# A mixture-of-experts and cross-attention kernel: the first attention and the router in one walk

## The chip, the cores and the metric

The kernel runs on one core of a Trainium2 chip. The metric is the time of one launch in microseconds on the device; the median of three runs is quoted. The engines are named as in the profile: PE is TensorE (PEld its weight loads), DVE is VectorE, ACT is ScalarE, POOL is GpSimd, SP is SyncE, which here only issues transfers. A "q" behind the name means that engine's instruction queue.

## The reference, cut to what matters

`x` and `ctx_1024` are 16 x 128 x 256, float32: 16 tiles of 128 tokens by 256 channels. Four residual layers follow each other. The change touches the first and the beginning of the second.

```python
def reference(x, ctx_1024, ...):
    # layer 0, one causal head of 256; every batch entry is one tile
    h = _layernorm(x)
    q, k, v = h @ w_q, ctx_1024 @ w_k, ctx_1024 @ w_v
    scores = where(causal, q @ k.T / sqrt(256), -inf)
    x = x + softmax(scores) @ v
    # layer 0, mixture of 8 experts, two for each token
    h = _layernorm(x)
    topk_scores, topk_idx = top_k(h @ gate_w.T, 2)
    probs = softmax(topk_scores)
    x = x + sum_over_two(probs * (silu(h @ w1) * (h @ w2)) @ w3)
    # layer 1: attention with 16 heads of 16, then a feed-forward with
    # activations and weights rounded to 8-bit steps
    x = x + _L1_xattn(ctx_1024, _layernorm(x), ctx_1024, ...)
    x = x + _L1_ffn(_layernorm(x), ...)
    return x

def _layernorm(x, eps=1e-05):
    return (x - mean(x)) / sqrt(var(x) + eps)
```

## The kernel before

Tokens stay in SBUF as `xs`, 16 tiles of 128 x 256. Every engine has a program of its own, in one block each; they are held together by semaphores alone, written by hand. A helper `steps(eng, count, stages)` walks over tiles: `stages` is a list of (ahead, function), and in step t each function is called, in the order of the list, for tile t + ahead. The middle of a walk is a hardware loop over two tiles. So the order of the list is the order in which an engine meets its work, and an engine waits in that order.

**Start.** SP loads the three weight matrices of the first attention, then x in four quarters, then the experts' weights. ScalarE issues six small loads. POOL builds constants. TensorE multiplies two weight matrices into one (`m0`, line 617), and two small ones (line 619). VectorE takes the statistics of all 16 tiles (line 1193) and works out all 16 reciprocal roots at once (`rstds`, lines 1151 to 1170), for which ScalarE takes the square root (`roots`, line 939) with a table load ahead of it and behind it.

**The attention walk** (`steps` over 16 tiles in each engine). VectorE: `[(4, a_norm), (0, a_finish), (2, a_v_low), (2, a_mask), (2, weights_low)]`. TensorE: `[(0, attend), (2, projections), (1, prob_transpose), (3, transposes), (2, scores)]`. ScalarE: `[(1, exps), (2, qk_copy), (2, v_copy), (1, pt_copy), (3, transposed), (2, weights_high)]`. `a_finish` divides by the sum of probabilities, adds to x and takes the statistics for the next norm; `attend` (line 663) of the next tile waits for these statistics, as both use bank 1 of PSUM.

Beside the attention, one piece of the experts' weights comes in at each step, 128 x 1536 float32: SP loads it into one of two places of `raw` (line 359), ScalarE writes its high half in float16 (`weights_high`, line 975, times 64), and VectorE the low half, which is the rest of `raw * 64` less the high half (`weights_low`, line 1232). The contexts of the tiles come in over POOL's queue (line 456).

**The router walk** starts when all 16 tiles are finished. VectorE works out the 16 reciprocal roots as at the start, ScalarE switches tables twice, TensorE multiplies ten times for nothing (`idle_products`, line 609). Then for each tile: VectorE normalises (`b_norm`, line 1184), ScalarE writes the high half in float16 (`b_high`, line 986), VectorE the low half (`b_low`, line 1250), TensorE transposes (line 677), ScalarE copies (line 989), TensorE multiplies once for nothing and then with the router's matrix (line 686), VectorE copies 8 scores (line 1246). SP stores each tile's two halves to DRAM as `rows_kept`. Then comes the arithmetic of the two best experts, the placing of tokens, and the experts' walk over 39 tiles.

The three reciprocal roots of layer norms in layer 0 and before the last layer go over `rstds`. The norm before the second attention has another form: per tile, an aggregate on VectorE (line 1439), an addition and a power of minus one half on POOL (lines 577 and 580).

## Time and profile before

| | us |
|---|---|
| median of three runs | 546.05 |
| lowest, highest | 544.83, 546.38 |
| the profiled execution | 544.7 |
| its span, from the first to the last instruction | 543.0 |

| engine | busy us | share of the span |
|---|---|---|
| PE | 439.0 | 81% |
| PEld | 351.5 | 65% |
| DVE | 444.0 | 82% |
| ACT | 315.4 | 58% |
| POOL | 247.5 | 46% |

Durations come from the profiled execution; a time of launch is 1.7 us longer than its span. An engine's busy share is a mean over stages that have different limits, so a change in one stage is to be read from that stage: the stretch of time that it fills and the waits within it. In a row of the timeline the first number is the start in us from the span's beginning, the second how long it took; "x8" says that eight instructions are merged in the row; the bracket gives idle time of the engine before it and what ended it. An instruction's duration runs into that of the next on its engine by about 0.1 us, so that the distance between starts is the better measure of what one costs.

### The profile page before, as it was taken

Reading aid. Unit: us, or ns where it says so; the run is one execution under the profiler, and the core shown is the slowest. Engines: PE = TensorE matmul, PEld = TensorE weight load, DVE = VectorE, ACT = ScalarE, POOL = GpSimd, SP = SyncE. Lnnn points to the kernel's source line nnn. Section 1 sums busy time; section 2 is a strip of 40 time slices with the busy share of each in tenths; the row PEclk is TensorE's granted clock in tenths of the full one; section 3 lists DMA queues with packets and bytes.
Section 4 is the critical chain, followed back from the end, with each engine's and each line's share of the span. In section 5 each row is a group of like instructions: output and inputs, shape, how many; then the busy total and the mean of one; then the engine's idle time right before and its main releaser. Section 6 shows DMA issues by size and latency. Waiting matters only on the chain.

```text
span 543.0 us, 14351 instructions
## 1 busy us (share of the span) xinstructions
PE 439.0 (81%) x5032; PEld 351.5 (65%) x5032; DVE 444.0 (82%) x1000; ACT 315.4 (58%) x775; POOL 247.5 (46%) x402
## 2 busy tenths in 40 slices
PE   3487877875799999999999856988888982877693
PEld 2477776452699999999998743767767761332341
DVE  2488888678699998998899634899999987999893
ACT  1477777555243554445445343899999996365650
POOL 6011110000468666766666368488888841000054
PEclk9999999785899999999999995899999997799987
DMA  7365553133122223212312169300000000000012
GB/s 237 118 210 201 206 197 135 50 107 54 41 52 68 63 69 106 65 61 64 116 59 58 50 148 150 63 21 20 20 19 13 17 2 1 1 0 0 1 63 94
DMA packets 27570, 40.99 MB, mean 75 GB/s; under 512 B 5552, under 2 KB 22224, under 8 KB 27536
## 3 DMA queue, kind: packets, MB, share of 16 engines
q1 hardware_dynamic: 19088, 24.99, 14.4%
q0 software_dynamic: 7680, 15.51, 11.2%
q8 instruction: 14, 0.23, 0.2%
q10 hardware_dynamic: 768, 0.09, 0.1%
q14 instruction: 20, 0.16, 0.1%
HBM read 31.26 MB, written 9.32 MB: 75 GB/s over the span
## 4 chain that ended last, share of the span: by engine, by line
PE 40%; DVE 22%; ACT 16%; issue 12%; DMA 5%; DVEq 2%; POOL 1%; SPq 1%; ACTq 1%; POOLq 0%
PE ps L731 18%; PE ps L742 7%; ACT region_w L1072 5%; ACT region_w L1081 3%; DVE nm L1446 2%; ACT region_w L975 2%; PE ps L609 2%; DMA xs<-in_x 2%; DVE region_w L1550 2%; PE ps L635 2%; DVE region_w L1572 2%; PE ps L640 1%; DVE region_w L1453 1%; PE ps L720 1%; ACT region_w L1065 1%
## 5 line engine op out<-in xcount | busy, mean ns | idle before, releaser
L731 PE MATMUL ps<-region_r,region_x 128*128 128x128 f16 x1872 | 112.2, 220 | 3.6 <-DVE region_x L1360 2.0
L731 PEld LDWEIGHTS ps<-region_r,region_x 128*128 128x128 f16 x1872 | 108.8, 99 | 5.5 <-issue 2.7
L1072 ACT ACTIVATE region_w<-ps,nm 128x128 f32<-128x128 f32 x256 | 77.3, 435 | 6.9 <-DVE nm L1446 6.9
L491 POOL DMA_INDIRECT planes<-region_r,dest_i x39 | 48.4, 1241 | 44.5 <-DVE region_r L1353 44.5
L1010 ACT ACTIVATE region_r<-ps 128x512 f32<-128x512 f32 x39 | 23.3, 597 | 75.6 <-PE ps L731 75.6
L742 PE MATMUL ps<-region_r 128*128 128x256 f16 x468 | 58.7, 276 | 2.2 <-DVE region_r L1347 2.2
L484 POOL DMA_INDIRECT xg_row<-rows_kept,source_i x39 | 39.7, 1017 | 32.3 <-DVE source_i L1319 16.3
L1453 DVE TENSOR_TENSOR region_w<-ps,region_w 128x512 f16<-128x512 f32 x64 | 43.9, 686 | 6.9 <-ACT region_w L1081 4.6
L742 PEld LDWEIGHTS ps<-region_r 128*128 128x128 f16 x468 | 44.7, 99 | 7.4 <-DVE region_r L1366 2.5
L1446 DVE TENSOR_REDUCE nm<-ps 128x4 f32<-128x512 f32 x64 | 43.5, 681 | 3.8 <-PE ps L813 3.8
L1081 ACT CAST region_w<-ps 128x512 f16<-128x512 f32 x64 | 42.6, 666 | 2.8 <-PE ps L823 2.7
L823 PE MATMUL ps<-ident,region_w 128*128 128x128 f32 x256 | 43.2, 294 | 0.4
L456 POOL DMA_DIRECT2D region_r<-in_ctxT x16 | 11.8, 740 | 64.7 <-PE ps L650 64.7
L843 PEld LDWEIGHTS ps<-region_w 128*128 128x128 f16 x768 | 27.2, 96 | 19.0 <-DVE region_w L1453 11.0
L609 PE MATMUL ps<-wguT,ident_b 128*128 128x512 bf16 (+1 forms) x115 | 31.4, 366 | 9.8 <-DVE zam L1510 7.9
L520 POOL TENSOR_TENSOR region_w<-region_w,parity 128x256 f16<-128x256 f16 x64 | 38.1, 625 | 1.3
L843 PE MATMUL ps<-region_w 128*128 128x17 f16 x768 | 29.2, 171 | 11.6 <-DVE region_w L1453 11.6
L1342 DVE SCALAR_TENSOR_TENSOR region_r<-ps,region_r 128x512 f32<-128x512 f32 x39 | 26.9, 690 | 13.7 <-ACT region_r L1010 12.9
L823 PEld LDWEIGHTS ps<-ident,region_w 128*128 128x128 f32 x256 | 28.2, 145 | 9.3 <-issue 6.5
L1014 ACT CAST region_r<-region_r 128x512 f16<-128x512 f32 x39 | 24.1, 619 | 16.0 <-DVE region_r L1342 16.0
L1232 DVE SCALAR_TENSOR_TENSOR region_w<-region_x,region_w 128x1536 f32 (+1 forms) x16 | 28.1, 1758 | 6.2 <-ACT region_w L975 6.2
L813 PE MATMUL ps<-region_w 32*128 32x256 f16 x384 | 28.4, 283 | 0.9 <-DVE region_w L1458 0.9
(244 smaller groups left out, 1010.5 us busy)
## 6 DMA issues: line engine op xcount, KB each, us to landing
region_x<-in_experts SPq DMA_DIRECT2D x16, 768.0 KB, 4.4
xs<-in_x SPq DMA_DIRECT2D x4, 512.0 KB, 9.1
region_r<-in_ctxT POOLq DMA_DIRECT2D x16, 128.0 KB, 3.4
rows_kept<-region_x SPq DMA_DIRECT2D x16, 128.0 KB, 2.3
region_w<-in_ctxT SPq DMA_DIRECT2D x16, 128.0 KB, 2.1
out_x<-region_r SPq DMA_DIRECT2D x16, 128.0 KB, 1.7
xs<-planes POOLq DMA_DIRECT2D x2, 768.0 KB, 10.7
region_x<-planes SPq DMA_DIRECT2D x4, 256.0 KB, 4.1
```

The source lines that it names most:

```text
L484: pool.indirect_dma_start(out=xg_row[:, n % 2, :], in_=rows_kept[:, :], out_offset=None, in_offset=bass.IndirectOffsetOnAxis(ap=source_i[: ...
L491: pool.indirect_dma_start(out=planes[:, :], in_=y_out[:, n % 2, :], in_offset=None, out_offset=bass.IndirectOffsetOnAxis(ap=dest_i[:, n:n ...
L520: ins = nc.gpsimd.tensor_tensor(to[:, k.p, :, par, :], khl[k.p][:, n, :, :], parity[:, par:par + 1].unsqueeze(2).to_broadcast([P, DC, P]), ...
L609: mm(out, unit[weights.dtype][:, :], weights, start=True, stop=True)
L731: last = mm(bank(1 + 2 * k.p + n // HC)[:, n % HC * P:(n % HC + 1) * P], w[:, c, n * P:(n + 1) * P], xgT[:, k.p, (a + c) * P:(a + c + 1) * P],
L742: last = mm(bank(6 + k.p)[:, 0:D], a[:, k.p, c * P:(c + 1) * P], w[:, c // 2, c % 2 * D:(c % 2 + 1) * D], start=(m == 0), stop=(m == len(t ...
L823: last = nc.tensor.transpose(bank(2 + s % 2)[:, j * P:(j + 1) * P], pr1[:, s % 2, j * P:(j + 1) * P], ident[:, :])
L843: last = mm(bank(k.p)[:, h * (DH + 1):(h + 1) * (DH + 1)], a[:, s % 2, at:at + P], v[:, k.p, h, :], start=(m == 0), stop=(m == len(terms) ...
L1072: last = act.activation(pr1[:, s % 2, j * P:(j + 1) * P], bank(4 + s)[:, j * P:(j + 1) * P], ACT.Exp, bias=nm1[:, s, j:j + 1])
L1081: act.copy(pTh[:, s % 2, :], bank(2 + s % 2)).then_inc(c_tc, 1)
L1446: nc.vector.tensor_reduce(nm1[:, s, :], b4, axis=AX.X, op=ALU.max, negate=True).then_inc(c_sm, 1)
L1453: tt(pTl[:, s % 2, :], bank(2 + s % 2), pTh[:, s % 2, :], ALU.subtract).then_inc(c_tl, 1)
```

## The change

- A new helper `attention_and_router` drives both walks on each engine. It has no hardware loop; every step is written out. Five steps ahead of tile 0 it begins (`AHEAD`), and in the last four attention steps it calls the router's stages for tiles of its own count (`BESIDE`): router step -3 in attention step 12, -2 and -1 in step 13, 0 to 2 in step 14, 3 to 5 in step 15. Router steps 6 to 15 follow alone.
- Norms of both walks go tile by tile: statistics and aggregate on VectorE, an addition and a power on POOL (`norm_root`; from tile 6 on one call serves two rows at once, tile s + 5 of the first norm and tile s - 1 of the second). `rstds(0)`, `rstds(1)` and ScalarE's two square roots there go.
- `weights_low` on VectorE covers 1280 of 1536 columns and is called for tile s + 1, where it was s + 2. POOL does the other 256 (`weights_rest`, a scaling and a subtraction). `raw` has three places instead of two.
- `b_low` moves from VectorE to POOL.
- SP loads the contexts, which was POOL's; the value weights of the first attention come over ScalarE's queue. Context t + 2 and weights t + 3 alternate in SP's queue.
- The fold products write to bank 5 and stand ahead of the wait for constants. `attend` waits for the finish of the tile before, no longer for its statistics. The ten idle products between the walks go, and the one for each router tile has 256 columns, not 512.
- VectorE's order: mask and maximum are stages of their own, and so are reciprocal, finish and statistics, with other work between them.

```diff
+    AHEAD, NEXT = 5, 6
+    LOW = 1280
+    B_IDLE = 256
+        raw = [stage[:, 0:HALF], region_x[:, T * D - HALF:T * D], region_x[:, T * D - 2 * HALF:T * D - HALF]]
+        BESIDE = {T - 4: (-3,), T - 3: (-2, -1), T - 2: (0, 1, 2), T - 1: (3, 4, 5)}
+        def at_once(step, stages):
+            for ahead, stage_of in stages:
+                t = step + ahead
+                if 0 <= t < T:
+                    stage_of(Tile(t, t % 2, t // 2))
+        def attention_and_router(a_stages, b_stages):
+            for s in range(-AHEAD, T):
+                at_once(s, a_stages)
+                for u in BESIDE.get(s, ()):
+                    at_once(u, b_stages)
+            for u in range(BESIDE[T - 1][-1] + 1, T):
+                at_once(u, b_stages)
...
 SP
-            for dst, src in ((wqT, wq0T), (wkT, wk0T), (wv, wv0)):
+            for dst, src in ((wqT, wq0T), (wkT, wk0T)):
...
+            def load_context(t):
+                at_least(sp, a_s, t - 1)
...
+            def load_weights(t):
+                at_least(sp, w_lo, t - 2)
+                at_least(sp, w_lo_rest, t - 2)
+                sp.dma_start(raw[t % 3], experts[t, :, :]).then_inc(w_in[t % 3], 16)
+            load_x(0)
+            load_context(0)
+            load_context(1)
+            for n in range(3):
+                load_x(n + 1)
+                load_weights(n)
+            for t in range(T):
+                if t + 2 < T:
+                    load_context(t + 2)
+                if t + 3 < T:
+                    load_weights(t + 3)
...
 POOL
-            steps(pool, T, [(2, load_context)])
+            def norm_root(s):
+                row = s + AHEAD
+                some = slice(0 if row < T else 1, 2 if row >= NEXT else 1)
+                if row < T:
+                    pool.wait_ge(a_mv, row + 1)
+                if row >= NEXT:
+                    pool.wait_ge(a_mv2, row - NEXT + 1)
+                nc.gpsimd.tensor_scalar(norm_ve[:, row, some], norm_mv[:, row, some, 1], EPS, None,
+                                        ALU.add).then_inc(norm_v, 1)
+                pool.wait_ge(norm_v, row + 1)
+                nc.gpsimd.tensor_tensor(norm_rs[:, row, some], norm_ve[:, row, some],
+                                        minus_half[:, :].to_broadcast([P, some.stop - some.start]),
+                                        ALU.pow).then_inc(norm_r, 1)
+            def weights_rest(k):
+                rest = raw[k.t % 3][:, LOW:HALF]
+                pool.wait_ge(w_hi, k.t + 1)
+                nc.gpsimd.tensor_scalar(rest, rest, WS, None, ALU.mult).then_inc(pool_step, 1)
+                pool.wait_ge(pool_step, 10 + k.t + 1)
+                nc.gpsimd.tensor_tensor(w_low[:, k.t, LOW:HALF], rest, w_high[:, k.t, LOW:HALF],
+                                        ALU.subtract).then_inc(w_lo_rest, 1)
+            def b_low(k):
+                pool.wait_ge(b_hi, k.t + 1)
+                nc.gpsimd.tensor_tensor(rows[:, k.t, D:2 * D], xn[:, k.p, :], rows[:, k.t, 0:D],
+                                        ALU.subtract).then_inc(b_lo, 1)
+            for s in range(-AHEAD, T):
+                norm_root(s)
+                at_once(s, [(1, weights_rest)])
+                if s == T - 1:
+                    norm_root(T)
+                for u in BESIDE.get(s, ()):
+                    at_once(u, [(2, b_low)])
+            for u in range(BESIDE[T - 1][-1] + 1, T):
+                at_once(u, [(2, b_low)])
...
 TensorE
             def attend(k):
-                at_least(pe, a_fin, k.t)
+                at_least(pe, a_f2, k.t)
...
-            steps(pe, T, [(0, attend), (2, projections), (1, prob_transpose), (3, transposes), (2, scores)])
-            pe.wait_ge(a_fin, T)
-            pe.wait_ge(w_hi, T)
-            idle_products(10, bank(7), expert_row)
             def router(k):
-                idle_products(1, bank(7), expert_row)
+                idle_products(1, bank(6)[:, 0:B_IDLE], expert_row[:, 0:B_IDLE])
...
-            steps(pe, T, [(1, b_transposes), (0, router)])
+            attention_and_router([(0, attend), (2, projections), (1, prob_transpose), (3, transposes), (2, scores)],
+                                 [(0, router), (2, b_transposes)])
...
 ScalarE
-            roots(0)
...
             def b_high(k):
                 act.wait_ge(b_xn, k.t + 1)
+                act.wait_ge(w_lo, min(T, T - 2 + k.t // 4))
+                act.wait_ge(w_lo_rest, min(T, T - 2 + k.t // 4))
                 act.copy(rows[:, k.t, 0:D], xn[:, k.p, :]).then_inc(b_hi, 1)
...
+            attention_and_router([(1, exps), (2, qk_copy), (2, v_copy), (1, pt_copy), (3, transposed),
+                                  (2, weights_high)], [(1, b_turned), (2, b_high)])
...
 VectorE
             def a_norm(k):
                 at_least(dve, a_tr, k.t - 1)
-                normalise(xn[:, k.p, :], k).then_inc(a_xn, 1)
+                dve.wait_ge(norm_r, k.t + 1)
+                ts(xn[:, k.p, :], xs[:, k.t, :], norm_mv[:, k.t, 0, 0:1], norm_rs[:, k.t, 0:1],
+                   ALU.subtract, ALU.mult).then_inc(a_xn, 1)
...
-                stt(w_low[:, k.t, :], raw[:, k.p, :], WS, w_high[:, k.t, :], ALU.mult,
+                stt(w_low[:, k.t, 0:LOW], raw[k.t % 3][:, 0:LOW], WS, w_high[:, k.t, 0:LOW], ALU.mult,
                     ALU.subtract).then_inc(w_lo, 1)
-            steps(dve, T, [(4, a_norm), (0, a_finish), (2, a_v_low), (2, a_mask), (2, weights_low)])
-            rstds(1, a_fin, T)
             def b_norm(k):
                 at_least(dve, b_tr, k.t - 1)
                 at_least(dve, b_lo, k.t - 1)
...
-            steps(dve, T, [(3, b_norm), (2, b_low), (0, b_route)])
+            attention_and_router([(4, a_norm), (0, a_recip), (AHEAD, a_early_stats), (0, a_finish), (1, weights_low),
+                                  (AHEAD, a_early_moments), (2, a_v_low), (0, a_stats), (2, a_mask),
+                                  (0, a_moments), (2, a_max)], [(3, b_norm), (0, b_route)])
```

## Rows read from the trace of the kernel before

**Rows 1.** Windows: stretch, its length, each engine's busy us (instructions), clock, DMA

```profile
29.30:88.00 58.70, 47.41 (x325) 43.30 (x326) 50.27 (x105) 42.85 (x106) 9.36 (x13) 1.00 0.59 204
...
96.10:101.00 4.90, 3.66 (x8) 1.36 (x9) 3.01 (x15) 1.35 (x2) 0.00 (x0) 0.50 0.02 3
101.00:119.30 18.30, 17.63 (x117) 12.91 (x115) 13.48 (x49) 12.29 (x33) 0.00 (x0) 0.96 0.31 106
```

**Rows 2.** Timeline of the start: start us, duration us, instruction

```profile
9.85 1.41 DVE L1193 BATCH_NORM_STATS2 stat<-xs 128x6 f32<-128x256 f32 x4 [9.85 <-DMA xs<-in_x]
...
15.53 1.40 DVE L1193 BATCH_NORM_STATS2 stat<-xs 128x6 f32<-128x256 f32 x4 [0.97 <-DMA xs<-in_x]
...
19.59 0.73 DVE L1184 TENSOR_SCALAR region_r<-xs,ln 128x256 f32<-128x256 f32 x2
...
21.27 2.08 PE L635 MATMUL ps<-region_r 128*128 128x128 f32 x8 [0.46 <-ACT region_r L946]
...
25.79 1.51 ACT L975 ACTIVATE region_w<-region_x 128x1536 f16<-128x1536 f32 x1
```

**Rows 3.** Timeline of the attention walk: products of tiles 0, 7, 13, a step

```profile
29.34 0.70 PE L663 MATMUL ps<-region_r 128*128 128x256 f32 x2
...
57.81 1.76 DVE L1232 SCALAR_TENSOR_TENSOR region_w<-region_x,region_w 128x1536 f32 x1 [0.45 <-ACT region_w L975]
...
59.49 0.41 DVE L1184 TENSOR_SCALAR region_r<-xs,ln 128x256 f32 x1
...
60.13 0.48 DVE L1225 SCALAR_TENSOR_TENSOR xs<-ps,prcp,xs 128x256 f32 x1 [0.16 <-DVE prcp L1223]
...
61.33 0.67 PE L663 MATMUL ps<-region_r 128*128 128x256 f32 x2 [1.02 <-DVE stat L1228]
61.43 0.28 DVE L1210 SCALAR_TENSOR_TENSOR region_r<-ps,causal 128x128 f32<-128x128 f32 x1
...
64.77 0.28 ACT L966 COPY region_r<-ps 128x128 f32<-128x128 f32 x1
...
88.01 0.67 PE L663 MATMUL ps<-region_r 128*128 128x256 f32 x2 [0.46 <-DVE stat L1228]
```

**Rows 4.** Waits from 30 to 96 us: us in total, times, longest us

```profile
PE ps L663 <- DVE stat L1228: 12.1, 14, 1.2
DVE region_w L1232 <- ACT region_w L975: 5.5, 15, 0.7
```

**Rows 5.** Groups by line and form: busy us, mean ns; last, one line's min/median/max ns

```profile
L1439 DVE BATCH_NORM_AGGREGATE moment<-stat 128x2 f32<-128x6 f32 x12 | 2.1, 172 | 0.0
...
L580 POOL TENSOR_TENSOR rstd<-ln,minus_half 128x1 f32<-128x1 f32 x12 | 6.8, 569 | 1.0
L577 POOL TENSOR_SCALAR ln<-moment 128x1 f32<-128x1 f32 x12 | 2.7, 222 | 0.1
...
L556 POOL TENSOR_TENSOR ln<-ln,minus_half 128x4 f32<-128x4 f32 x1 | 1.1, 1057 | 4.2 <-DVE ln L1181 4.2
...
L515 POOL TENSOR_TENSOR region_w<-region_w x16: 667/670/702, 315.8 to 436.9; 128x256 f16<-128x256 f32 x16
```

**Rows 6.** Line 359, the loads of the experts' weights, 768 KB each

```profile
L359 SPq DMA_DIRECT2D region_x<-in_experts x16: 340/346/2269, 4.8 to 87.0; - x16
...
DMA to landing us min/median/max: 4.0/4.4/12.6
```

**Rows 7.** Timeline in the experts' walk, and one line's min/median/max ns

```profile
201.83 0.67 DVE L1347 TENSOR_TENSOR region_r<-region_r 128x512 f16<-128x512 f32 x1
202.03 0.53 POOL L479 TENSOR_TENSOR slot_w<-two_shares 128x1 f32<-128x1 f32 x1
...
L479 POOL TENSOR_TENSOR slot_w<-two_shares x39: 192/261/528, 139.8 to 299.6; 128x1 f32<-128x1 f32 x39
```

**Rows 8.** Timeline of the end of both walks

```profile
98.53 4.19 PE L609 MATMUL ps<-region_w,ident_h 128*128 128x512 f16 x10 [1.24 <-DVE stat L1228]
...
119.16 0.17 DVE L1246 COPY region_r<-ps 128x8 f32<-128x8 f32 x1 [0.48 <-PE ps L686]
```

More of the change, by code:

```diff
@@ L170, in block_program @@
         sc, pr, prT = take([2, P]), take([2, P]), take([2, P])
+        norm_mv = take([T + NEXT, 2, 2])
+        norm_ve, norm_rs = take([T + NEXT, 2]), take([T + NEXT, 2])
         nmax = sb("nmax", [P, 2])
@@ L175, in block_program @@
         take = Carve(region_x)
-        raw = take([2, HALF])
         take = Carve(region_x)
@@ L297, in block_program @@
             sem(n) for n in ("r_d", "r_e", "r_one", "r_rank", "r_slot", "r_hot", "r_at", "r_source")]
-        w_in = [sem("w_in0"), sem("w_in1")]
-        w_hi, w_lo = sem("w_hi"), sem("w_lo")
+        w_in = [sem(f"w_in{n}") for n in range(3)]
+        w_hi, w_lo, w_lo_rest = sem("w_hi"), sem("w_lo"), sem("w_lo_rest")
+        a_st, a_mv, a_mv2, norm_v, norm_r = [sem(n) for n in ("a_st", "a_mv", "a_mv2", "norm_v", "norm_r")]
         kept = sem("kept")
@@ L323, in block_program @@
         e_out = [sem(f"e_out{n}") for n in range(QT)]
-        st0, st2, a_f1, a_f2, c_f1, c_f2, c_f3, e_f = [
-            sem(n) for n in ("st0", "st2", "a_f1", "a_f2", "c_f1", "c_f2", "c_f3", "e_f")]
+        a_f1, a_f2, c_f1, c_f2, c_f3, e_f = [
+            sem(n) for n in ("a_f1", "a_f2", "c_f1", "c_f2", "c_f3", "e_f")]
         NBD = P // DH
@@ L350, in _, with load_x @@
             x_v = x.rearrange("b s d -> s b d")
-            for dst, src in ((wqT, wq0T), (wkT, wk0T), (wv, wv0)):
+            for dst, src in ((wqT, wq0T), (wkT, wk0T)):
                 sp.dma_start(dst, src.rearrange("(c p) h -> p c h", p=P)).then_inc(w_loaded, 16)
-            for n in range(4):
+            def load_x(n):
                 some = slice(n * T // 4, (n + 1) * T // 4)
                 sp.dma_start(xs[:, some, :], x_v[:, some, :]).then_inc(x_loaded[n], 16)
-            def load_weights(k):
-                at_least(sp, w_lo, k.t - 1)
-                sp.dma_start(raw[:, k.p, :], experts[k.t, :, :]).then_inc(w_in[k.p], 16)
-            steps(sp, T, [(2, load_weights)])
+            def load_context(t):
+                at_least(sp, a_s, t - 1)
+                sp.dma_start(ctT[:, t % 2, :, :],
+                             ctxT[t, :, :].rearrange("(c p) s -> p c s", p=P)).then_inc(ctx_loaded[t % 2], 16)
+            def load_weights(t):
[13 more added lines that the diff above has]
+                    load_weights(t + 3)
             def keep(k):
@@ L676, in b_transposes @@
                 for c in range(DC):
-                    last = nc.tensor.transpose(bank(k.p)[:, c * P:(c + 1) * P],
+                    last = nc.tensor.transpose(bank(2 * k.p)[:, c * P:(c + 1) * P],
                                                xn[:, k.p, c * P:(c + 1) * P], ident[:, :])
@@ L927, in _ @@
                 act.dma_start(dst, src).then_inc(fold_loaded, 16)
-            for dst, src in ((bdv[:, :], wv1_blocks),
+            for dst, src in ((wv, wv0.rearrange("(c p) h -> p c h", p=P)), (bdv[:, :], wv1_blocks),
                              (gwT[:, :, :], gate_wT.rearrange("(c p) e -> p c e", p=P))):
@@ L969, in _, with b_turned @@
             nc.scalar.preload_act_table(ACT.Exp)
-            act.wait_ge(bd_loaded, 16 * 4)
+            act.wait_ge(bd_loaded, 16 * 5)
             act.activation(sig[:, 0, :], clips[:, :], ACT.Exp, scale=-1.0).then_inc(sig_exp, 1)
             def weights_high(k):
-                act.wait_ge(w_in[k.p], (k.half + 1) * 16)
-                act.mul(w_high[:, k.t, :], raw[:, k.p, :], WS).then_inc(w_hi, 1)
-            steps(act, T, [(1, exps), (2, qk_copy), (2, v_copy), (1, pt_copy), (3, transposed),
-                           (2, weights_high)])
-            roots(1)
-            nc.scalar.preload_act_table(ACT.Exp)
+                act.wait_ge(w_in[k.t % 3], (k.t // 3 + 1) * 16)
+                act.mul(w_high[:, k.t, :], raw[k.t % 3], WS).then_inc(w_hi, 1)
             def b_high(k):
                 act.wait_ge(b_xn, k.t + 1)
+                act.wait_ge(w_lo, min(T, T - 2 + k.t // 4))
+                act.wait_ge(w_lo_rest, min(T, T - 2 + k.t // 4))
                 act.copy(rows[:, k.t, 0:D], xn[:, k.p, :]).then_inc(b_hi, 1)
+            def b_turned(k):
                 act.wait_ge(b_tr, k.t + 1)
                 at_least(act, b_r, k.t - 1)
-                act.copy(xT[:, k.p, 0:D], bank(k.p)[:, 0:D]).then_inc(b_f, 1)
-            steps(act, T, [(0, b_high)])
+                act.copy(xT[:, k.p, 0:D], bank(2 * k.p)[:, 0:D]).then_inc(b_f, 1)
+            attention_and_router([(1, exps), (2, qk_copy), (2, v_copy), (1, pt_copy), (3, transposed),
+                                  (2, weights_high)], [(1, b_turned), (2, b_high)])
             act.wait_ge(r_d, 1)
@@ L1406, in gathered @@
                 for t in range(a, b):
[L1407 removed]
+                    nc.vector.bn_stats(stat[:, t, :], xs[:, t, :]).then_inc(a_st, 1)
             for n in range(PLAIN):
                 gathered(n)
[L1411 to L1412 removed]
+            dve.wait_ge(a_st, T + FIRST)
+            moments(slice(0, FIRST)).then_inc(a_mv, 1)
             nc.vector.memset(rc1[:, :], 0.0).then_inc(st_done, 1)
```

104 lines of the change are left out of this document (55 added, 49 removed).

## The prediction

> **What bounds the kernel now.** I read the busy time by stage first [rows 1]. The work up to the first router arithmetic has four stretches. Until 21.3 us nothing of attention is under way; the attention walk runs from 21.3 to 98.5 us; VectorE then works out 16 reciprocal roots while TensorE multiplies for nothing; and the router walk fills 101 to 119.3 us. Everything behind 119.3 us (543.0 less that, 423.7 us) is left as it is but for the names of semaphores. So the change decides how many of the first 119.3 us remain.
>
> Next came the timeline of the start [rows 2]. The first quarter of x is there at 9.85 us, but the first normalisation starts at 19.59: VectorE waits for the last quarter (15.53), then works twelve small instructions for all 16 tiles, with a round trip to ScalarE. Projections start at 21.27.
>
> Then one step of the attention walk [rows 3]. Attention products (L663) of tiles 0 and 13 start at 29.34 and 88.01: 13 steps of 4.51 us. VectorE's times from one start to the next, from 57.81 on: low halves 1.68; normalise and reciprocal 0.64; finish, statistics and the subtraction of values 1.30; then mask and maximum. A norm, a statistic or a value subtraction of 256 columns is done in 0.41 to 0.43 and lets the next one start after some 0.33; what is above that is a result waited for. The list of waits shows what closes the circle [rows 4]: L663 waits for the statistics (14 times, 12.1 us), and the low halves wait for ScalarE's high halves (15 times, 5.5 us) of the same step. Neither engine is full, each waits for the other once per step.
>
> **The change, part by part.**
>
> *Start.* The fold products no longer wait for POOL's constants and for the value weights, so they come sooner and stay off the path. Statistics of tile 0 start at about 9.6 (one 256 KB load fewer stands before x on SP's queue, but it goes over ScalarE's at the same time; I credit 0.25). Then: statistics 0.42, aggregate 0.17, POOL's addition 0.22 and power 0.57 [rows 5], some 0.2 of hand-overs, so normalise at 11.2; from there to the projections it was 1.68 (19.59 to 21.27), less some 0.1 for the second norm that no longer stands beside it: 12.8 against 21.27. ScalarE must also have all its six small loads, of which the last now goes out one issue later; I put their landing at 12 (2 us behind x's first quarter, an estimate), so it is hidden, just. Gain 8.4. Bounds: 9.5 if x comes first, and 3 if the loads hold it, because the high half of tile 0 is wanted 4.5 us behind the projections (25.79 against 21.27), now at 17.3, and its load goes out behind three quarters of a megabyte of x and context; the first weights took up to 12.6 us to land [rows 6].
>
> *A step of the walk, VectorE.* From start to start: normalise 0.32, reciprocal 0.1, early statistics 0.33 (this fills the wait between reciprocal and finish), finish 0.40, low halves of 1280 columns 1.41 (1.68 less 256 columns; 1536 take 1.76, so 256 are 0.27), two aggregates 0.2, values 0.33, statistics 0.33, mask and maximum 0.2 each, and 0.15 for the mask's result: 3.97. The lag of one tile takes away the wait for ScalarE's high halves, and the attention product now waits for the finish alone. TensorE's own circle is 3.8: from L663 at 61.33 to the copy of the transposed probabilities, done 65.05, then the next L663 [rows 3]. So VectorE's 3.97 is the floor.
>
> *A step, POOL.* Behind VectorE's aggregate come addition 0.22, power 0.57 to 0.74 (two columns from tile 6 on; one is 0.57, four are 1.06), a scaling of 256 columns at about 0.4 (one operand; between the 0.22 of one column and the 0.67 of the subtraction), the subtraction 0.67 (L515, the same kinds of operands) [rows 5], with hand-overs 2.5 us. All beside VectorE; 2.5 fits into the 2.6 that VectorE has from one low half to the next (4.0 less 1.41), with 0.1 to spare.
>
> *A step, SP.* Contexts and weights share one queue now, and the context of tile t+3 goes out behind weights t+3, which wait for POOL's rest of tile t. From the attention product of t-1: 0.77 to the reciprocal, 0.83 to the low half, 1.49, then POOL's 2.5: 5.5. Issue, then 768 KB in 4.4 us and the 128 KB behind it, 4.95 with the issue (the second part is what 768 KB in 2 to 2.5 us beyond the first bytes makes of 128 KB) [rows 6]; then value product to the next attention product, 2.4 (3.8 less the 1.4 that stand ahead of it). That is 12.9 us for three steps, 4.29 each. If the two share the DMA engines and the context lands 1 us sooner, it is 3.96. I take 4.2, nearer to the first since one queue carries both. Saving 0.31 x 13 = 4.1 us. Bounds: 3.97 (7.0 saved) and 4.9 (5.0 lost), if POOL's chain and VectorE's low halves stand one behind the other, with 1 us more for POOL's pieces.
>
> *Port.* A POOL product of one column (L479, median 261 ns) took 0.53 us at 202.03, while VectorE subtracted two SBUF operands from 201.83 [rows 7]: it ended with it. The low halves have two SBUF operands as well, and now POOL works in the same step. So a subtraction of POOL in flight could hold a low half for up to 0.67.
> The Trainium skill ("SBUF — State Buffer", on the two separate sides of SBUF) says that VectorE with two SBUF inputs and a GpSimd operation that reads SBUF take a port pair that is an exclusive lock for the whole instruction. By that rule, which the row agrees with, POOL's offload is free only where it misses the low halves.
>
> *The end.* Now: from L663 of tile 13 (88.01) to the last copy of scores (119.16 + 0.17) 31.3 us [rows 8]: 8.1 for products 13 and 14, 4.9 of finish and roots, 18.3 for 16 router tiles of 1.1 each [rows 1]. After: nine router norms and six router tiles stand in the last four steps. Counted from the attention product of 13: TensorE waits in order for the transposes of router tiles 0 and 1, whose norm stands behind VectorE's last maximum, so product 14 comes at 5.7, and 15 at 11.3 behind the transposes of tile 4; finish 12.6, moments 13.3, POOL's last root 14.3 and behind it the low part of tile 5 (0.67), low part 6 at 15.7, which frees norm 8. The last seven tiles run in a circle norm 0.41, high 0.41, low part 0.67 on POOL, 0.1 of hand-overs, over two tiles: 0.8; TensorE about as much (1.1 less 256 idle columns and the waits for VectorE's low part). I take 0.85: norm 15 at 21.6, its transposes, copy, router product and copy 1.7: 23.3. The two ScalarE square roots and their table loads go. Ten idle products go too; they stood from 98.53 to 102.7 [rows 8]; the granted clock was 0.50 (1.2 GHz) ahead of 101 us and 0.96 on the mean behind it [rows 1]. TensorE is thinly used in steps 14 and 15, so I add 0.5: 23.8, a gain of 7.5. Bounds: 10 (no wait at product 14) and 0 (1.5 us a tile at the lower clock).
>
> *Sum.* 8.4 + 4.1 + 7.5 = 20.0 us. Span 543.0 - 20.0 = 523.0; the profiled execution took 1.7 more than its span, so 524.7. It was 1.35 below the median, 546.05; for a median I forecast 546.05 - 20.0 = 526.
>
> **The rivals.** (a) *Everything overlaps*: steps of 3.97, product 14 not held: 8.4 + 7.0 + 9.0, so 521.6. For it, no engine is full at 4.2; against it, SP's one queue. (b) *Feed*: SP's chain is longer than I counted, steps at 4.7, and the start waits for weights (gain 6): 6 - 2.5 + 7.5 = 11, so 535. For it, DMA engines are 0.59 busy in the walk [rows 1] and each transfer waits for a POOL result; against it, the other 0.41. (c) *The lock*: POOL's subtraction catches each low half: 13 x 0.67 = 8.7 back, so 534.7. For it the 0.1 to spare; against it, a delay once made also moves POOL's chain. (d) *The clock* falls in steps 14 and 15 and ten router tiles run at 1.5: 7 back, 533. For it the 0.50 at 96 us; against it, TensorE is near full in the tail, as it was when the clock came back. (e) *Slower*: POOL and VectorE exclude each other for all their work, a step becomes 3.97 + 2.5 = 6.5; 13 x 2.0 = 26 lost against 15.9 gained: 556. It decides from 4.51 + 15.9 / 13 = 5.7 us a step. Against it: next to VectorE's PSUM reads, POOL's L515 kept 667 to 702 ns over 16 [rows 5]. (f) *It isn't what it says*: the input of tile 0 is not what the start waits for, ScalarE's loads or the first weights are; the walk starts at 19 and its steps stay: 8 gained at the end, 538.
>
> **How the numbers follow.** My forecast 0.48, own range 521.5 to 531; (a) 0.12, (b) 0.12, (c) 0.07, (d) 0.08, (f) 0.06; (e) 0.05, and 0.02 for no change by several of them. The range 519 to 536 takes in all of (a), and (b), (c), (d), and leaves out (e), (f) and tails. A measurement of this kernel tells 0.3% (1.6 us) from no change. Faster 0.93, within 0.02, slower 0.05.
>
> **What would show it.** Right: projections of tile 0 near 12.8; L663's successors 4.2 apart; no ScalarE square root ahead of the last tile's finish; the last score copy near 99. Wrong: TensorE idle before the value product with a DMA as releaser (b); low halves over 1.49 us, or idle before them with POOL as releaser (c); a granted clock of 0.5 for over 5 us before the last score copy (d); the high half of tile 0 waiting for its load (f).

## The result: 539.8 us, a third of the gain that was forecast

The changed kernel took 539.77 us (median of four runs, 537.83 to 541.07), the kernel before 546.21 beside it (four runs, 544.83 to 546.78): ratio 0.9883, interval 0.9845 to 0.992. It is faster by 6.4 us, where 20 were forecast, and 3.8 us outside the range. The profiled execution of it took 541.07 us, its span 539.4; it is the slowest of the four. In two kernels below, e5 and e11, the profiled execution took over 1.5% more than the fastest of its kernel; their medians and ratios are without it, and no place in it is compared.

From the page of the changed kernel, busy time and share of the span:

```profile
PE 444.8 (82%) x5022; PEld 361.5 (67%) x5022; DVE 432.8 (80%) x992; ACT 307.8 (57%) x770; POOL 296.7 (55%) x478
```

VectorE has 11.2 us less than before and POOL 49 more, TensorE 5.8 more with fewer idle columns, at a lower granted clock (0.912 on the mean of the span, 0.937 before). That says nothing yet about the path. The stages do. Start of the changed kernel (start us, duration us, instruction), the rows that answer to [rows 2]:

```profile
8.69 0.43 DVE L1250 BATCH_NORM_STATS2 stat<-xs 128x6 f32<-128x256 f32 x1 [8.69 <-DMA xs<-in_x]
...
9.42 0.23 POOL L500 TENSOR_SCALAR region_r<-region_r 128x1 f32<-128x1 f32 x1 [1.47 <-DVE region_r L1261]
9.74 0.59 POOL L503 TENSOR_TENSOR region_r<-region_r,minus_half 128x1 f32<-128x1 f32 x1
10.37 0.41 DVE L1266 TENSOR_SCALAR region_r<-xs,region_r 128x256 f32<-128x256 f32 x1 [1.04 <-POOL region_r L503]
...
10.93 0.64 PE L691 MATMUL ps<-ident,region_r 128*128 128x128 f32 x2 [2.45 <-DVE region_r L1266]
12.16 0.20 ACT L1030 ACTIVATE sig<-clips 128x2 f32<-128x2 f32 x1 [1.75 <-DMA clips<-in_clip_down]
12.77 0.98 PE L702 MATMUL ps<-region_r 128*128 128x128 f32 x3 [1.20 <-ACT region_r L1005]
```

The first projections come at 12.77, where 12.8 was forecast, though not quite by the way that was counted. Statistics, addition, power and normalise stand one behind another, but from 8.69 on, and the normalise is there at 10.37 instead of 11.2. The transposes end at 11.57; their copy stands behind a sigmoid on ScalarE, which waited for its small load until 12.16, and starts only at 12.27. So the loads did hold the start, by 0.7 us. The normalise was 0.8 us early, what stood behind it 0.8 us late: two errors cancelled, and the number was met by luck.

The same stretches as in [rows 1] (stretch, length, busy us and instructions of PE, PEld, DVE, ACT and POOL, granted clock, DMA share, GB/s):

```profile
12.77:21.76 8.99, 8.77 (x46) 7.93 (x46) 4.94 (x15) 4.19 (x12) 1.84 (x6) 0.72 0.76 281
21.76:82.99 61.23, 50.91 (x325) 44.15 (x325) 51.60 (x137) 40.48 (x105) 36.40 (x55) 1.00 0.59 194
82.99:88.00 5.01, 3.67 (x25) 3.28 (x25) 4.75 (x15) 4.32 (x9) 3.81 (x5) 1.00 0.08 25
88.00:92.00 4.00, 3.43 (x17) 2.91 (x17) 2.54 (x6) 2.61 (x10) 3.25 (x5) 0.68 0.20 68
92.00:96.00 4.00, 2.77 (x12) 2.43 (x13) 2.11 (x9) 1.50 (x5) 3.25 (x5) 0.50 0.10 33
...
104.00:108.00 4.00, 4.00 (x22) 3.81 (x22) 1.73 (x6) 1.95 (x6) 1.89 (x3) 0.50 0.25 86
```

Three things are to be seen. The walk takes 61.23 us for 13 steps, 4.71 each, with no engine full: VectorE 51.6, TensorE 50.9. The clock falls to 0.50 (1.2 GHz) behind 88 us and stays there to the end of the router tiles, though TensorE, less busy at first (2.77 of 4.00 us from 92 to 96), is busy 4.00 us of 4.00 in the last window shown. And from attention product 13 (82.99) to the last copy of scores (113.99 + 0.17) it takes 31.2 us, as long as before (31.3).

| | before | forecast | changed kernel |
|---|---|---|---|
| projections of tile 0 | 21.27 | 12.8 | 12.77 |
| attention product 0 | 29.34 | 20.9 | 21.76 |
| a step, us | 4.51 | 4.2 | 4.71 |
| attention product 13 | 88.01 | 75.5 | 82.99 |
| product 13 to the last copy, us | 31.3 | 23.8 | 31.2 |
| first router arithmetic | 119.36 | 99.4 | 114.19 |

So 0.9 + 6.6 + 7.4 us, 14.9 in all, are missing in three places. Behind the first router arithmetic the profiled execution took 425.2 us, the one before 423.6. The same code behind that point took 420.9 to 425.6 in the executions of the kernels below, with no order that follows their edits, so I read a kernel's stages by the time of that instruction and its worth by medians. One trace of each kernel is no exact measure either: in e2, e3 and e6, whose walk up to there is the changed kernel's, product 13 comes at 81.8 to 83.2, so a difference of places under 1.5 us says little by itself.

**The step.** One turn of the circle in the changed kernel, the successors of [rows 3]:

```profile
40.32 0.43 DVE L1281 TENSOR_TENSOR v1l<-ps,v1h 128x256 f16<-128x256 f32 x1 [1.05 <-ACT v1h L1014]
...
40.51 0.70 PE L730 MATMUL ps<-region_r 128*128 128x256 f32 x2
...
42.16 0.15 DVE L1286 RECIPROCAL prcp<-psum_row 128x1 f32<-128x1 f32 x1
...
42.94 1.47 DVE L1303 SCALAR_TENSOR_TENSOR region_w<-region_x,region_w 128x1280 f16<-128x1280 f32 x1
44.34 0.17 DVE L1261 BATCH_NORM_AGGREGATE region_r<-stat 128x2 f32<-128x6 f32 x1
44.60 0.22 POOL L500 TENSOR_SCALAR region_r<-region_r 128x2 f32<-128x2 f32 x1 [2.51 <-DVE region_r L1261]
44.90 0.72 POOL L503 TENSOR_TENSOR region_r<-region_r,minus_half 128x2 f32<-128x2 f32 x1
...
45.70 0.87 POOL L510 TENSOR_SCALAR region_x<-region_x 128x256 f32<-128x256 f32 x1
...
46.66 0.67 POOL L512 TENSOR_TENSOR region_w<-region_x,region_w 128x256 f16<-128x256 f32 x1
...
47.40 0.36 SPq L388 DMA_DIRECT2D region_x<-in_experts  x1
47.80 0.43 SPq L382 DMA_DIRECT2D region_r<-in_ctxT  x1
...
52.27 1.13 PE L707 MATMUL ps<-region_r 128*128 128x256 f32 x4 [1.49 <-DMA region_r<-in_ctxT]
...
54.75 0.70 PE L730 MATMUL ps<-region_r 128*128 128x256 f32 x2
```

From product 40.51 to product 54.75 there are three steps and 14.24 us. It is the circle that the forecast counted at 12.9: product to reciprocal 1.65 (0.77 counted), to the low half 0.78, to the aggregate 1.40, POOL's four pieces up to SP's issue 3.06 (2.5), from there to the value product 4.87 (4.95), to the attention product 2.48 (2.4). The reciprocal comes late because the value product was late: VectorE takes its work in order, the subtraction of values stood waiting for ScalarE's high half (1.05 us), and statistics, mask, maximum and the next normalise stood behind it and ahead of the reciprocal. Waits of the changed kernel from 22 to 76 us (total us, times, longest):

```profile
DVE v1l L1281 <- ACT v1h L1014: 7.1, 9, 1.5
PE ps L707 <- DMA region_r<-in_ctxT: 6.6, 7, 1.6
```

Both waits of [rows 4] are gone, and this one stands in their place: the value product waits for its context, the sign named for rival (b).

**The end.** The last attention product and a router tile of the changed kernel (its transposes L736, the idle product L676, the router product L745):

```profile
95.44 1.06 PE L730 MATMUL ps<-region_r 128*128 128x256 f32 x2
...
101.83 0.67 PE L736 MATMUL ps<-ident,region_r 128*128 128x128 f32 x2
102.29 0.42 PE L676 MATMUL ps<-region_w,ident_h 128*128 128x256 f16 x1
102.50 0.86 PE L745 MATMUL ps<-gwT,region_r 128*128 128x8 f32 x4
103.22 0.67 PE L736 MATMUL ps<-ident,region_r 128*128 128x128 f32 x2
```

Product 14 comes at 88.53, 5.5 us behind 13 (5.7 forecast), 15 at 95.44, 12.45 behind (11.3). From 101 us on TensorE is the bound at 1.39 a tile, with no gap, where 0.85 was forecast: all of it runs at 1.2 GHz. So of the 7.4 us that the end took too long, 1.15 were there at product 15, and 6.2 came behind it (18.7 us from product 15 to the last copy, 12.5 forecast).

### The profile page after: what moved, and what is told of

The parts are those of the page before. It is cut to its first block, busy times and chain, and to the rows that moved or that the text cites. A ratio compares the mean times of both kernels' runs of the same rounds, so it can differ in the third digit from the quotient of the medians.

```text
span 539.4 us, 14064 instructions
## 1 busy us (share of the span) xinstructions
PE 444.8 (82%) x5022; PEld 361.5 (67%) x5022; DVE 432.8 (80%) x992; ACT 307.8 (57%) x770; POOL 296.7 (55%) x478
## 4 chain that ended last, share of the span: by engine, by line
PE 38%; DVE 22%; ACT 14%; issue 11%; DMA 8%; POOL 3%; DVEq 1%; ACTq 1%; SPq 1%; POOLq 0%
PE ps L792 17%; PE ps L803 7%; ACT region_w L1129 6%; DMA region_r<-in_ctxT 3%; ACT region_w L1138 3%; DVE nm L1517 2%; DVE region_w L1621 2%; DVE region_w L1303 2%; PE ps L676 2%; DMA clips<-in_clip_down 2%; DVE region_w L1643 1%; PE ps L707 1%; PE ps L745 1%; PE ps L736 1%; DVE region_w L1524 1%
## 5 line engine op out<-in xcount | busy, mean ns | idle before, releaser
L803 PE MATMUL ps<-region_r 128*128 128x256 f16 x468 | 57.5, 273 | 1.9 <-DVE region_r L1418 1.9
L904 PEld LDWEIGHTS ps<-region_w 128*128 128x128 f16 x768 | 27.3, 97 | 19.3 <-DVE region_w L1524 11.1
L676 PE MATMUL ps<-wguT,ident_b 128*128 128x512 bf16 (+1 forms) x115 | 30.1, 351 | 9.8 <-DVE zam L1581 7.9
L953 PE MATMUL ps<-region_w,wguT 128*128 (+3 forms) x96 | 23.6, 381 | 6.4 <-DVE region_w L1621 6.0
L1430 DVE COPY region_x<-region_w 128x2048 f16 x39 | 26.5, 680 | 2.6 <-issue 1.3
## 6 DMA issues: line engine op xcount, KB each, us to landing
xs<-planes POOLq DMA_DIRECT2D x2, 768.0 KB, 11.3
```

Source lines behind the costliest of these rows:

```text
L676: mm(out, unit[weights.dtype][:, :], weights, start=True, stop=True)
L803: last = mm(bank(6 + k.p)[:, 0:D], a[:, k.p, c * P:(c + 1) * P], w[:, c // 2, c % 2 * D:(c % 2 + 1) * D], start=(m == 0), stop=(m == len(t ...
L904: last = mm(bank(k.p)[:, h * (DH + 1):(h + 1) * (DH + 1)], a[:, s % 2, at:at + P], v[:, k.p, h, :], start=(m == 0), stop=(m == len(terms) ...
```

## The experiments

Theory after the result: (F) the context that stands behind 768 KB in SP's queue costs 0.5 us a step; (C) the granted clock costs the end. The rival to both is (P), that POOL's work blocks VectorE's low halves. The table has all 11 runs: medians, ratios to the kernel before with their 95% intervals, and the start of the first router arithmetic in the profiled execution:

| kernel | median us | ratio | interval | arithmetic at |
|---|---|---|---|---|
| e1: context ahead of the weights | 533.46 | 0.977 | 0.973 to 0.9811 | 107.80 |
| e2: 512 idle columns a router tile | 541.67 | 0.992 | 0.989 to 0.9951 | 115.40 |
| e3: ten idle products before tile 6 | 541.24 | 0.9895 | 0.9867 to 0.9922 | 116.14 |
| e4: e1, e2 and e3 together | 530.94 | 0.9735 | 0.9688 to 0.9783 | 106.59 |
| e5: e1, idle products in the last steps | 529.52 | 0.9687 | 0.964 to 0.9733 | |
| e6: only these idle products | 534.52 | 0.9789 | 0.9728 to 0.985 | 110.34 |
| e7: e1, no low halves on POOL | 532.39 | 0.9749 | 0.9712 to 0.9787 | 105.07 |
| e8: no router tile beside the attention | 541.51 | 0.9905 | 0.9865 to 0.9945 | 115.97 |
| e9: e7, idle products, 512 columns | 525.56 | 0.9615 | 0.9575 to 0.9655 | 100.94 |
| e10: e9 with POOL's 256 columns | 530.48 | 0.9672 | 0.9621 to 0.9723 | 105.15 |
| e11: the changed kernel again | 538.93 | 0.9856 | 0.9816 to 0.9896 | |

**e1, the context issued ahead of the weights.** A third place for contexts makes it possible to issue context t+3 where context t+2 stood, so that it no longer waits behind POOL's part of the weights.

```
-                at_least(sp, a_s, t - 1)
-                sp.dma_start(ctT[:, t % 2, :, :], ...).then_inc(ctx_loaded[t % 2], 16)
+                at_least(sp, a_s, t - 2)
+                sp.dma_start(ctT[:, t % 3, :, :], ...).then_inc(ctx_loaded[t % 3], 16)
...
-                if t + 2 < T:
-                    load_context(t + 2)
+                if t + 3 < T:
+                    load_context(t + 3)
```

> Contexts have three places instead of two, so that context t+3 goes out ahead of weights t+3 and waits only for the scores of tile t. Theory (the feed): the walk's step of 4.71 us is set by context t+3 standing behind weights t+3, which wait for POOL's part of tile t; without that the value products wait for no transfer, the step falls to 4.1 to 4.2 and the time by 13 x 0.55 = 7 us against the changed kernel, to 532 or 533. Rival (the port): VectorE's low halves and POOL's work hold each other; then the waits for contexts go and the step stays at 4.5 to 4.7, the time above 537.

Waits of e1 from 22 to 76 us:

```profile
PE ps L708 <- DMA region_r<-in_ctxT: 1.8, 2, 0.9
```

A weights load of e1 and the context behind it in SP's queue:

```profile
53.66 0.36 SPq L388 DMA_DIRECT2D region_x<-in_experts  x1
54.06 0.43 SPq L382 DMA_DIRECT2D region_r<-in_ctxT  x1
```

From its timeline, the attention products of tiles 0 and 13:

```profile
21.59 0.70 PE L731 MATMUL ps<-region_r 128*128 128x256 f32 x2
...
75.53 0.70 PE L731 MATMUL ps<-region_r 128*128 128x256 f32 x2
```

4.15 us a step instead of 4.71, the first router arithmetic 6.4 us earlier, the median 6.3 us lower. (F) is shown in so far as the late context set the step: with the wait for it all but gone (1.8 us for 6.6) the step is shorter, and the intervals of the ratios do not touch (0.973 to 0.9811, and 0.9845 to 0.992). But not the way through the queue became shorter. In e1, too, each context goes out 0.40 us behind a weights load, and it lands 4.4 us after its issue on the median (4.3 in the changed kernel). It is the context that is wanted one step later: with the third place it has a step more of lead. The order alone, with two places, was not run.

**e2 and e3, the clock at the router tiles alone.** e2 multiplies 512 columns for nothing in each router tile, as the kernel before did; e3 puts the ten idle products back, ahead of router tile 6; e4 is e1, e2 and e3 together. The first edit is e2's, the second e3's.

```
-                idle_products(1, bank(6)[:, 0:B_IDLE], expert_row[:, 0:B_IDLE])
+                idle_products(2, bank(6)[:, 0:B_IDLE], expert_row[:, 0:B_IDLE])
```
```
+                if k.t == BESIDE[T - 1][-1] + 1:
+                    idle_products(10, bank(7), expert_row)
```

> Two idle products of 256 columns for each router tile instead of one, as many columns as before the change. Theory (the clock is held down by too little work per router tile): the granted clock returns to 1.00 in the tail, a router tile takes 0.95 to 1.1 us instead of 1.39, and the time falls by some 3 us. Rival (what lifted the clock before the change was the block of ten idle products alone): the clock stays at 0.50, each tile takes 0.21 us more, and the time rises by 2 to 3 us.

> Ten idle products of 512 columns ahead of the first router tile that stands alone, the one of 256 columns per tile as changed. Theory (the block lifts the clock): 4.2 us of products at the low clock, then the clock at 1.00 and ten tiles at 0.85 to 0.95 us instead of 1.39: 4.2 lost, 4.5 to 5 gained, the time within 1 us of the changed kernel. Rival (the 256 columns per tile don't hold it): the clock rises and falls again, or doesn't rise, and the time is 3 to 4 us longer.

> All three edits together. If feed and clock are the two causes and add up: 7 us from the feed, and the tail at the high clock with the block of ten idle products paid, 0 to 2 us: 530 to 533. If the two overlap (a faster walk only makes TensorE emptier in its last steps), less than the sum.

A window of e2 in the middle of its router tiles:

```profile
104.00:108.00 4.00, 4.00 (x22) 3.69 (x22) 1.32 (x5) 1.45 (x5) 1.97 (x3) 0.50 0.22 70
```

And the timeline of e3 from the ten products on (the first row holds also the idle product of a tile):

```profile
101.14 4.69 PE L676 MATMUL ps<-region_w,ident_h 128*128 128x512 f16 x11
...
106.71 0.27 PE L676 MATMUL ps<-region_w,ident_h 128*128 128x256 f16 x1
...
107.43 0.27 PE L676 MATMUL ps<-region_w,ident_h 128*128 128x256 f16 x1
...
113.95 0.42 PE L676 MATMUL ps<-region_w,ident_h 128*128 128x256 f16 x1
```

In e2 nothing lifts the clock, and a tile costs 1.60 us: wider idle products at 0.50 are only more work, as its rival said. In e3 the idle product goes from 0.42 to 0.27 and a tile from 1.39 to 0.72 once the ten are through, so the clock is what makes a tile slow. That holds for the tiles that stood ready for TensorE; from 109 us on they wait for VectorE's norm, and two take 2.1 us. And the ten with the one behind them took 4.69 us, and the last two tiles fell back: arithmetic at 116.14, later than 114.19. Lifting the clock once it is down doesn't pay here. Nor does a gain show in e4: its median is 2.5 us under that of e1, but the intervals overlap (0.9688 to 0.9783, and 0.973 to 0.9811), and from product 13 to the arithmetic it takes 33.3 us, where e1 takes 32.3.

**e6 and e5, the clock kept up.** Six idle products of 256 columns go ahead of the transposes of router tiles 0 to 8, where TensorE waits in steps 13 to 15 anyway; e5 has e1's edit too.

```
             def b_transposes(k):
+                if k.t <= 8:
+                    idle_products(6, bank(2 * k.p)[:, D:D + B_IDLE], expert_row[:, 0:B_IDLE])
                 pe.wait_ge(b_xn, k.t + 1)
```

> The idle products of the version before in the changed kernel as it is, without the contexts. If the clock's price in the changed kernel is its own term, 5 to 6 us of 540 go, 534 to 535. If it is tied to the feed, less than 3 us.

> The contexts ahead of the weights, and six idle products of 256 columns in front of each of the first nine router transposes, where TensorE waits for a norm. Theory (the clock falls because TensorE waits in the last attention steps, and what follows can't lift it): the granted clock stays 1.00, products 14 and 15 come no later, and a router tile behind them takes 0.85 to 0.95 us instead of 1.39: 5 to 6 us under the version with contexts first, 527 to 529. Rival (the small products of the tail don't hold the clock): it falls in the tail anyway, and the time stays within 1.5 us of 533.

Windows of e6:

```profile
92.00:96.00 4.00, 3.58 (x33) 3.02 (x31) 2.35 (x9) 1.64 (x5) 3.04 (x6) 1.00 0.21 70
...
104.00:108.00 4.00, 3.52 (x21) 3.31 (x20) 1.96 (x7) 2.12 (x6) 2.26 (x4) 0.61 0.39 131
```

The clock holds 1.00 until 104, and the arithmetic comes 3.9 us earlier than in the changed kernel. Of these, 1.2 us were there at product 13 (81.82 for 82.99), before the first of the idle products; from product 13 on it is 2.7. The median is 4.4 to 5.3 us below those of the changed kernel (538.93, 539.77), but the intervals of the ratios (0.9728 to 0.985, and 0.9845 to 0.992 and 0.9816 to 0.9896) overlap at their ends. The trace bears (C) out, up to the stretch behind 104, where the clock fell again; the medians do so only in e9 below. On top of e1 (e5) the same edit gives 3.9 us by medians, with intervals that overlap by a hair (0.964 to 0.9733, and 0.973 to 0.9811).

**e7, POOL's part of the low halves taken away.** On top of e1, VectorE works all 1536 columns again, and POOL has the roots and the router's low parts. The waits of SP, ScalarE and VectorE for POOL's part go with it.

```
-                stt(w_low[:, k.t, 0:LOW], raw[k.t % 3][:, 0:LOW], WS, w_high[:, k.t, 0:LOW], ALU.mult,
+                stt(w_low[:, k.t, :], raw[k.t % 3], WS, w_high[:, k.t, :], ALU.mult,
                     ALU.subtract).then_inc(w_lo, 1)
...
-                at_once(s, [(1, weights_rest)])
```

> Contexts ahead of the weights, and VectorE makes all 1536 columns of the low half; POOL keeps roots and the router's low parts. With POOL's share the step was 4.27 us in its steady part, with the low half at 1.72 for 1.49. Theory (the port takes back what POOL takes over): the low half is 1.76, no longer drawn out, the step 4.2 to 4.3, the time within 1 us of the version with POOL's share. Rival (the share is worth its columns): the step rises by 0.25, the time by 3 us.

The changed kernel's timeline around one low half:

```profile
78.64 0.67 POOL L512 TENSOR_TENSOR region_w<-stage,region_w 128x256 f16<-128x256 f32 x1
...
78.92 1.73 DVE L1303 SCALAR_TENSOR_TENSOR region_w<-region_x,region_w 128x1280 f16<-128x1280 f32 x1
...
79.39 1.35 POOL L500 TENSOR_SCALAR region_r<-region_r 128x1 f32<-128x1 f32 x1
```

Its low halves from one place of the weights, min/median/max ns:

```profile
L1303 DVE SCALAR_TENSOR_TENSOR region_w<-region_x,region_w x10: 1473/1566/1733, 23.6 to 84.9; 128x1280 f16<-128x1280 f32 x10
```

The same line of e1 as a group by form (busy us, mean ns), with 1280 columns:

```profile
L1304 DVE SCALAR_TENSOR_TENSOR region_w<-region_x,region_w 128x1280 f16<-128x1280 f32 x10 | 17.3, 1728 | 0.4 <-ACT region_w L1035 0.4
```

And of e7, with 1536 columns:

```profile
L1300 DVE SCALAR_TENSOR_TENSOR region_w<-region_x,region_w 128x1536 f16<-128x1536 f32 x10 | 17.5, 1747 | 0.0
```

The low half began while L512 still had 0.39 us to go, and took 0.26 more than its shortest. POOL's addition of one column, 0.22 elsewhere, took 1.35 and ended at 80.74, 0.09 behind the low half. The rule of the Trainium skill ("SBUF — State Buffer", on the two separate sides of SBUF) that a VectorE instruction with two SBUF inputs and a GpSimd one that reads SBUF hold the shared ports exclusively, each for its whole length, is what these rows look like. By it the low half would have been 0.39 longer; the trace has 0.26. In e1, where the context no longer sets the step, the 1280 columns take 1728 ns on the mean; 1536 columns with POOL out of the way take 1747. So POOL's 256 columns save VectorE 0.02 us, and stand with 1.5 us (0.87 and 0.67) in POOL's chain ahead of the next load. e7's walk takes 21.88 to 73.85, 4.00 a step against 4.15, and the arithmetic comes 2.7 us earlier. The medians differ by 1.1 us, which the intervals don't tell from nothing. So that POOL's columns gain nothing is shown; that they cost something rests on the traces alone.

**e8, the router behind the attention.** All router stages after the last attention step: how much of the change is the walk in one?

```
-        BESIDE = {T - 4: (-3,), T - 3: (-2, -1), T - 2: (0, 1, 2), T - 1: (3, 4, 5)}
+        BESIDE = {}
```

> The changed kernel with all router stages behind the last attention step, none beside it. By the prediction the six router tiles beside the attention are worth 4 to 6 us; by the trace, in which product 14 comes 5.5 us behind 13 and product 15 6.9 us behind 14, they save little: the last products come 4 us sooner each step, six more tiles of 1.39 us follow (8.3 us), and the time is 1 to 3 us above the changed kernel's.

The last attention product comes at 89.82 instead of 95.44, and all 16 router tiles follow, most of them at 1.39 each; arithmetic at 115.97 against 114.19. With the clock down either way, six router tiles beside the attention are worth 1.8 us in the trace (1.2 counted from product 13), and 1.7 to 2.6 by medians, which the intervals (0.9865 to 0.9945, and 0.9845 to 0.992 and 0.9816 to 0.9896) don't tell from nothing.

**e9, e10 and e11, what the parts make together.** e9 is e7 with the idle products of e6 and e2; e10 is the same with POOL's 256 columns; e11 is the changed kernel once more, on the same chip.

> The edits that helped, together: contexts ahead of the weights, all columns of the low half on VectorE, six idle products of 256 columns ahead of the first nine router transposes, and two of 256 for each router tile. Without the last edit the clock fell again after seven tiles of the tail (at 100 us). Theory (512 columns per tile hold it, 256 do not): granted clock 1.00 to the last score copy, ten tiles at 0.95 to 1.1, 525 to 527 us. Rival (the tail loses the clock whatever the idle width, since VectorE's and POOL's circle leaves TensorE waiting): as the version with 256 columns, 528 to 530.

> The same with POOL's 256 columns of the low halves left as in the change. If the port takes back what POOL takes over, this is 0.5 to 2.5 us longer than the version with all columns on VectorE; if the share is worth its columns, 3 us shorter.

> The changed kernel itself, beside the two on one chip: 0.988 of the kernel before, some 540 us. With it the distance to the two versions is read on one chip: 11 to 15 us if feed, clock and port are the causes of what the forecast missed.

Most of the router tiles of e9 as one window:

```profile
88.00:100.00 12.00, 11.20 (x106) 10.45 (x104) 6.54 (x21) 7.57 (x21) 7.97 (x13) 1.00 0.33 110
```

From its timeline, attention product 13, the last copy of scores and the first arithmetic:

```profile
73.65 0.70 PE L728 MATMUL ps<-region_r 128*128 128x256 f32 x2
...
100.74 0.17 DVE L1316 COPY region_r<-ps 128x8 f32<-128x8 f32 x1 [0.41 <-PE ps L745]
...
100.94 0.29 DVE L1333 TENSOR_REDUCE rs<-region_r 128x16 f32<-128x128 f32 x1
```

The router's norms (L1311) and its low parts on POOL (L516) in the tail of e9:

```profile
95.36 1.44 POOL L516 TENSOR_TENSOR region_x<-region_r,region_x 128x256 f16<-128x256 f32 x2 [0.67 <-ACT region_x L1039]
96.13 0.82 DVE L1311 TENSOR_SCALAR region_r<-xs,region_r 128x256 f32<-128x256 f32 x1 [0.81 <-PE ps L736]
...
96.95 0.40 DVE L1311 TENSOR_SCALAR region_r<-xs,region_r 128x256 f32<-128x256 f32 x1
...
98.24 0.82 DVE L1311 TENSOR_SCALAR region_r<-xs,region_r 128x256 f32<-128x256 f32 x1 [0.81 <-PE ps L736]
```

e9 takes 525.56 us (523.57 to 528.43, six runs) against 538.93 of the changed kernel beside it: 13.4 us faster, the best kernel of this study, and at the time that was forecast for the change. The clock stays at 1.00 to the last router tile, 4.00 us a step, and product 13 to the last copy takes 27.3 us. e9 differs from e7 by the idle products alone, and this pair settles (C): the clock at 1.00 instead of 0.50 in the tail, 27.3 us from product 13 to the last copy instead of 31.2, a median 6.8 us lower, and intervals well apart (0.9575 to 0.9655, and 0.9712 to 0.9787). But at 1.00, too, two router tiles take 2.11 us (96.13 to 98.24), 1.05 each: every second norm takes 0.82 us instead of 0.40, while POOL works on low parts.

e10 is 4.9 us slower by medians, but the intervals overlap (0.9621 to 0.9723, and 0.9575 to 0.9655), and two of its six executions (526.2 and 526.3 us) lie within the range of e9's. Its step is 4.09. In its profiled execution, 532.4 us, the clock fell in spite of the same idle products (0.88 from 80 to 84 us, 0.50 from 84 to 88), and product 15 came 15.7 us behind 13, in e9 12.3. Why it fell there and not in e9 isn't settled.

## Why the prediction was wrong

Right were that the two waits of [rows 4] go, that TensorE is held at products 14 and 15 (5.5 and 12.45 us behind 13, for 5.7 and 11.3), and that the floor of a step is VectorE's: in e7 and e9 it is busy 51.1 of 52 us, in e1 52.7 of 53.9. Two numbers were met by luck. The start (12.77 for 12.8) came from two errors of 0.8 that cancelled. And the floor, counted at 3.97, is 4.00 in e7 and e9, but there with 1536 columns, for which the same count gives 0.27 more, 4.24; with 1280 columns, in e1, it is 4.15.

Wrong in size, each with its step of the prediction:

- *Start to product 0.* I moved the whole 8.07 us (21.27 to 29.34) with the start; it took 8.99. The granted clock was 0.72 on the mean in that stretch, and 1.00 in the same stretch of the kernel before; that this is the whole of the 0.9 us was not tested.
- *A step, SP: "12.9 us for three steps, 4.29 each"*, of which I took 4.2, a little off it towards the 3.96 for a context that lands 1 us sooner. It didn't: from SP's issue to the value product it took 4.87 us, for 4.95 counted. The circle itself was mis-sized in two terms: POOL's scaling of 256 columns at 0.4, measured 0.87, and product to reciprocal at 0.77, measured 1.65, because a late value product also makes everything late that VectorE has queued behind the subtraction of values. Rival (b) said 4.7, and it was 4.71. 6.6 us.
- *The end: "I take 0.85".* It was 1.39 a tile, with the clock at 0.50: rival (d), which forecast ten tiles at 1.5 and 7 us, and it was 7.4. I had counted against it that TensorE is nearly full in the tail. It was full, and the clock did not come back. But (d) has the size right in part by luck: with the clock at 1.00 (e9 beside e7) only 3.9 of the 7.4 us come back. The other 3.5 are missing at the full clock, too: in e9 product 15 comes 12.3 us behind 13, for 11.3, and the circle of norm, high half and low part takes 1.05 a tile, for 0.8, with every second norm at 0.82 for the 0.41 counted. What e9's own idle products cost in these 3.5 was not separated.
- *POOL: "All beside VectorE".* Rival (c) is real in part: e1's low halves take 0.26 us more than the shortest of the changed kernel (1.73 for 1.47), not 0.67, so that POOL's columns gain nothing. In the changed kernel it was hidden behind the wait for contexts; with that gone it is worth 0.15 us a step in the traces (e1 and e7), which the medians don't tell from nothing.

The rivals were priced one at a time. (b) and (d) came together, and 6.6 + 7.4 is the shortfall but for 0.9. Neither brings the other (e1 has the short steps and still the low clock), but nothing excluded both, and I gave the pair no chance of its own: the range ended at 536, and each of them alone ends within it (535 and 533). With the edits of e1, e2, e6 and e7 together the forecast's time is there (e9, 525.6 for 526.0), but that is another kernel, and not by the forecast's split: steps 0.2 better than it, the end 3.5 us worse (27.3 for 23.8).

What stays open is what makes the clock rise and fall: a condition on TensorE's work was not isolated. Nor was it tried to put POOL's columns where VectorE reads PSUM.

## What to carry to other kernels

A small load that shares a queue with large ones is issued only when they are, waits included, and lands as late as they do: give it one more buffer and issue it a step earlier, before anything else. Work given to POOL beside a VectorE instruction with two SBUF operands isn't free; measure both durations when they meet, not apart. And where two rivals sit in different stages, price them together as well as apart.

## What the chip showed that I had not expected

- A granted clock of 0.50 with TensorE busy 4.00 of 4.00 us in four windows on end (96 to 112 us, in e2 and e8), with short float32 transposes and products of 8 columns. Ten 512-column f16 products brought it back (e3), doubled idle columns in each tile did not (e2), and idle products in the gaps before the fall kept it at 1.00 in e6 (until 104 us) and e9, but not in e10.
- POOL's scaling of 128x256 float32 by a constant takes 0.87 us, more than the subtraction of two operands of the same size (0.67); it took up to 2.20 beside a low half.
- A 128 KB load issued 0.40 us behind one of 768 KB in the same queue landed 4.3 us after its issue (median; 4.4 in e1), as the 768 KB did (4.4). In the kernel before, over POOL's queue, it was 3.4.
- A norm of 128x256 float32 takes 0.40 us alone and 0.82 beside POOL's low part (e9).
